# A graph network's gathered rows, weighed by VectorE with the weights in PSUM in place of SBUF

## The diff under test

A row's 14 weights are copied by VectorE from `edge` in SBUF to one of two places behind the ramp in its PSUM bank, right after the row's one-hot is built. The weighing waits for that copy and reads the weights from there. The gathered rows themselves stay in SBUF.

```diff
-                v, v_agg, s_zc, s_iota = fs("v"), fs("v_agg"), fs("zc"), fs("iota")
+                v, v_agg, s_zc, s_iota, s_weight = fs("v"), fs("v_agg"), fs("zc"), fs("iota"), fs("weight")
+
+                def weight(u):
+
+                    return ps_iota[:, P + u % 2 * JT:P + (u % 2 + 1) * JT]
...
                                 if n - 2 in starts:
                                     u = starts[n - 2]
                                     one_hot(hot[:, u % 2, :, :], A_REL, (i * rows_it + u) * JT, JT, WIN)
+                                    dve.tensor_copy(weight(u), edge[:, A_W, bass.ds((i * rows_it + u) * JT, JT)]).then_inc(s_weight, 1)
...
                                     dve.wait_ge(s_got[u % RB], i * (rows_it // RB * JT * 16) + (u // RB + 1) * JT * 16).then_inc(s_idx_free[u % RB], 1)
-                                    dve.tensor_tensor(rows[:, u % RB, :, :], rows[:, u % RB, :, :], per_edge(A_W, (i * rows_it + u) * JT, JT, F), ALU.mult).then_inc(s_wm, 1)
+                                    take(dve, s_weight)
+                                    dve.tensor_tensor(rows[:, u % RB, :, :], rows[:, u % RB, :, :], weight(u).rearrange("p (k o) -> p k o", o=1).to_broadcast([P, JT, F]), ALU.mult).then_inc(s_wm, 1)
```

## The computation

```python
def hetsann_conv(feat, src, dst, etype, edge_weight, W, Al, Ar, ...):
    h = typed_linear(feat[src], W, etype)
    h3 = h.reshape(-1, heads, out_dim)
    h_l = typed_linear(h, Al, etype).reshape(-1, heads, out_dim).sum(-1)
    h_r = typed_linear(h, Ar, etype).reshape(-1, heads, out_dim).sum(-1)
    att = jax.nn.sigmoid(jax.nn.leaky_relu(h_l + h_r, NEG_SLOPE))
    att = att * edge_weight[:, None]                      # the weighing
    msg = h3.transpose(0, 2, 1) * att[:, None, :]
    agg = jax.ops.segment_sum(msg, dst, num_segments=n_nodes)
    ...
```

## Where the time went without the edit

| | |
|---|---|
| time before, median of 3 | 4614.43 us (4612.69 to 4618.04) |
| span of the profiled execution | 4619.6 us |
| its mean granted TensorE clock | 0.857 |
| busy: PE, DVE, ACT, POOL | 3172.9, 3106.5, 1595.1, 3216.3 us |
| first gather of `fast_path(0)` | 152.6 us |
| first gather of `fast_path(1)`, its last | 2272.4 us, 3263.0 us |

### One profiled run, no edit

How to read it: one execution, slowest core, us unless ns; L and a number is a source line. 1 busy time by engine, 2 the same in 40 slices (tenths; PEclk the granted TensorE clock), 3 DMA queues, 4 the chain that set the end, 5 groups by cost and what they waited for, 6 DMA issues and landing times. The chain is left out here.

```text
span 4619.6 us, 63969 instructions
## 1 busy us (share of the span) xinstructions
PE 3172.9 (69%) x16327; PEld 1886.6 (41%) x16327; DVE 3106.5 (67%) x5197; ACT 1595.1 (35%) x3323; POOL 3216.3 (70%) x3214
## 2 busy tenths in 40 slices
PE   4577677767776777776555656555467878777897
PEld 3344445544454444544344434444232323323232
DVE  6776777767777677775545555555367877777787
ACT  3422323223232232323512112122244545555543
POOL 0577777777777777776377777777576777777464
PEclk7898988888888888888778777787689999999998
DMA  2333333333333333333322222222345656555675
GB/s 64 122 93 90 98 89 95 96 90 98 89 98 92 92 96 90 99 94 90 109 66 79 66 70 76 66 77 72 98 129 148 174 158 169 163 158 162 164 209 160
DMA packets 355351, 502.09 MB, mean 109 GB/s; under 512 B 93175, under 2 KB 215032, under 8 KB 354857
## 3 DMA queue, kind: packets, MB, share of 16 engines
q1 hardware_dynamic: 251737, 394.52, 26.2%
q0 software_dynamic: 100352, 102.96, 11.9%
q10 hardware_dynamic: 2896, 0.59, 0.1%
HBM read 290.63 MB, written 207.16 MB: 108 GB/s over the span
## 5 line engine op out<-in xcount | busy, mean ns | idle before, releaser
L834 POOL DMA_INDIRECT frows<-messages,fidx x2352 | 2292.8, 975 | 829.9 <-issue 669.6
L914 PE MATMUL fps_b<-hot_key,hot_lo 128*128 128x343 f32 x3136 | 1245.6, 504 | 415.9 <-PEq L70 409.7
L973 DVE TENSOR_TENSOR strip<-strip,fps_b 128x343 f32 x1568 | 788.9, 503 | 547.5 <-DVEq L70 532.5
L849 ACT ACTIVATE turned<-fps_t 128x512 f32<-128x512 f32 (+1 forms) x754 | 431.9, 573 | 1762.3 <-ACTq L70 1757.6
L904 PE MATMUL fps_sum<-hot,frows 128*64 128x80 f32 x4704 | 547.1, 300 | 599.9 <-PEq L70 599.9
L1173 POOL DMA_INDIRECT lrows<-messages,lidx x784 | 744.6, 950 | 287.9 <-issue 221.6
L914 PEld LDWEIGHTS fps_b<-hot_key,hot_lo 128*128 128x128 f32 x3136 | 542.5, 207 | 745.1 <-issue 697.6
L904 PEld LDWEIGHTS fps_sum<-hot,frows 128*64 128x64 f32 x4704 | 518.5, 193 | 692.3 <-issue 692.3
L943 DVE TENSOR_SCALAR hot_key<-iota_f,edge 128x343 f32<-128x343 f32 x1574 | 753.6, 479 | 0.2
L1362 ACT ACTIVATE pos<-l_c,coeff 128x896 f32<-128x896 f32 x392 | 394.6, 1007 | 550.1 <-PE l_c L1234 549.0
L1234 PE MATMUL l_c<-unit_t,unit_g 64*128 64x448 f32 x1568 | 428.0, 621 | 121.0 <-DVE acc L1162 74.3
(11 more groups left out here) (196 smaller groups left out, 1908.3 us busy)
## 6 DMA issues: line engine op xcount, KB each, us to landing
adj<-turned SPq DMA_DIRECT2D x696, 256.0 KB
edge<-adj SPq DMA_DIRECT2D x294, 448.0 KB
adj_x<-adj SPq DMA_DIRECT2D x98, 448.0 KB
frows<-messages,fidx POOLq DMA_INDIRECT x2352, 2.4
messages<-msg SPq DMA_DIRECT2D x14, 1120.0 KB, 4.6
lrows<-messages,lidx POOLq DMA_INDIRECT x784
adj<-turned SPq DMA_DIRECT2D x58, 64.0 KB
wh_g<-wh_rows SPq DMA_DIRECT2D x56, 32.0 KB, 2.0
```

The source lines that it names most:

```text
L834: pool.indirect_dma_start(rows[:, q, k, :], None, tab_l[l].ap(), bass.IndirectOffsetOnAxis(ap=idx[:, q, k:k + 1], axis=0)).then_inc(s_got[ ...
L849: act.activation(turned[j][:, 0:(b - a) * P], ps_t[j][:, 0:(b - a) * P], ACT.Copy).then_inc(s_t_free, 1)
L914: pe.matmul(ps_b[n % KB][:, 0:NT * TWIN], hot_lo[:, s % 2, k, :], hot_key[:, n % KB, :], start=True, stop=True).then_inc(s_b, 1)
L973: dve.tensor_tensor(part, part, ps_b[n % KB][:, 0:NT * TWIN].rearrange("p (h w) -> p h w", w=TWIN), ALU.add).then_inc(v, 1)
```

## Measured

The kernel now needs 0.50% less time.

| | before | after |
|---|---|---|
| time, median of 5 runs | 4614.43 us (4612.69 to 4618.04) | 4592.60 us (4591.20 to 4599.36) |
| span of the profiled execution | 4619.6 us | 4589.8 us (its own time 4592.45 us) |
| first to last gather, first stage | 2016.6 us | 1986.3 us |
| first to last gather, second stage | 990.6 us | 989.3 us |
| last gather to the end | 1356.6 us | 1356.3 us |

The ratio is 0.9950, with a 95% interval of 0.9938 to 0.9962: faster by 21.8 us between the medians.

What follows compares the result with a forecast made beforehand. GpSimd's back-to-back gathers were taken to bound the kernel where the change acts. Some 31 us from stage one and perhaps 4 us from stage two, with copies mostly in VectorE's slack, made about 34 us net: 4580 us, range 4565 to 4603.

Steps and rivals of the forecast that it cites:

- GpSimd sets the pace: Two fast-path gather stages: GpSimd never waits for a buffer, a gather every 1.25 us; stretched gathers bound any gain at 73 us.
- The second operand in PSUM frees the gathers: Weighing in both gather stages: with weights in PSUM it stops stretching gathers; its own 1.09 us stays.
- The step that carried the idea over to PSUM: The 1.31 us one-hot, one operand in PSUM and the other in SBUF, leaves its gathers at 0.94 us.
- The sizes by stage: Stage one: about 0.3 us for most of 112 rows, some 31 us; stage two: 56 rows, perhaps 4 us.
- The copies cost little: VectorE's copies of 14 numbers: about 0.2 us each, 34 us in all, inside its 294 us of slack.
- The 34 us of net gain: Whole kernel: about 34 us net from undisturbed gathers in both stages, giving 4580 us.
- the stretching that the hot-key operation causes stays: Gathers beside the hot-key operation: their stretching was expected to remain, with no size given.
- The rival: An SBUF operand still disturbs gathers, copies and waits fall on late VectorE and TensorE rows: about 4628 us; slower had 0.05.
- The forecast of 0.25 to 0.35 us: One-hot with both operands in SBUF: 168 one-hots at that stretch each give back 30 to 55 us, 4620 to 4645 us.

## Review

### Why the prediction was right, and where its sum was off

The main cause: in the two stages of gathers GpSimd waits for nobody and issues one gather every 1.25 us, and a gather that begins while VectorE works on a `tensor_tensor` with both inputs in SBUF stands still from about 0.1 us after its start until that instruction is over, and ends 0.82 us later. Weighing was such an instruction. With its weights in PSUM the time that gathers take beyond their ordinary 0.944 us where they overlap weighings (the stretch beside weighings) fell from 41.1 and 36.8 us (two profiles of before) to 2.3 and 2.2 us (two of after), all gathers together took 31.9 and 31.7 us less, and the time fell by 21.8 us in one comparison (ratio 0.9950, 0.9938 to 0.9962) and 31.1 us in another (0.9921, 0.9899 to 0.9943).

- GpSimd sets the pace: right. With 13 of 14 slices left unweighed VectorE had 145 us less to do, and the kernel took 4585.93 us, against 4589.14 us for the changed kernel beside it, which is no difference over four runs each. So far as these runs can tell, weighing costs the kernel time only through the gathers that it holds up.
- The second operand in PSUM frees the gathers: right, and shown by changing nothing else. The same instructions with the 14 weights copied to a tile in SBUF took 0.9998 of the time before (0.9986 to 1.0011), and the gathers took 974 ns on average again. Putting both operands of another operation, the one-hot of targets, in SBUF took 4690.67 us, 1.5% over the kernel before, and stretched the gathers by 109.9 us beside that operation, with 2.0 us left beside the weighings. The Trainium skill, in "SBUF — State Buffer", section "Who interferes with whom", says that a VectorE instruction with two SBUF inputs contends with a GpSimd instruction that reads SBUF, since its second input comes through a read interface that they share. The runs agree, if the gathers' reading of their indices in SBUF is what is held up; no run here separates that part of a gather.
- The step that carried the idea over to PSUM, that the one-hot of targets with one operand there leaves its gathers at 0.94 us: right, though the gather that was quoted for it, at 1009.28 us, was already running when the one-hot began at 1009.84 us, and a running gather is hardly longer even beside two inputs in SBUF. The one that counts is the next, which begins while the one-hot is at work (1009.84 to 1011.15 us) and takes 0.94 us all the same:

```profile
1010.53 0.94 POOL L834 DMA_INDIRECT frows<-messages,fidx  x1 [0.30 <-issue]
```

- The sizes by stage, 31 us for the first and 4 us for the second: near, and the first partly by luck. The first stage was 30.3 us shorter between the two profiles, and 29.3 us between the second pair. But the stretch beside weighings there was not 31 but 37 us, or 0.33 us for each of the 112 rows, and 35 us of it went; what other gathers lost brought that down to 30, and the sum had no term for it. In the second stage the stretch beside weighings was 4.2 us and all of it went, of which 1.3 us arrived (2.3 us in the second pair). There 50 of 56 weighings wait for their gather, and all but one of the 50 start 0.08 to 0.39 us after a gather did, where a weighing costs next to nothing.
- The copies cost little: right. They take 164 ns each, against the 0.2 us that was estimated. With the copies kept and the weighing reading SBUF the time was that of before (0.9998, 0.9986 to 1.0010), so copies and waits cost at most some 5 us by that interval.
- The 34 us of net gain: too large for the 21.8 us of the first comparison, nearer the 29.8 us between the two profiled spans and the 31.1 us of the second comparison. Two things were mis-sized. First, the sum was read from one execution of before that was slower than the timed ones. Its span of 4619.6 us is already 5.2 us over their median time, and a time is longer than its span (4592.45 us against 4589.8 after the change), so that execution stood about 8 us above the median (an estimate from these numbers), which makes up the 8 us between 29.8 and 21.8. In which instructions the timed runs of before were faster is open, as none of them was profiled; over 25 later runs the same kernel took 4606.93 to 4628.18 us. Second, nothing was to be taken back: "the stretching that the hot-key operation causes stays". Gathers of over 0.97 us that overlap a hot-key operation but no weighing lost 30.1 us before and 33.7 us after, 3.6 us more. Whether the change causes that is not shown: the sum was 34 us also where the copies were kept and nothing was gained, 29 us with the copies in SBUF. In the first profile after, each gather took 3 ns more on top, 7 us in all; in the second it did not. Whether those 7 us explain the rest of the difference between the two comparisons is open.
- The rival, no help from one operand in PSUM and a net loss from the copies at 4628 us: ruled out on both counts. With one operand in PSUM the stretch beside weighings all but vanished (2.3 and 2.2 us), and the copies without that benefit left the time at 4618.78 us, beside 4620.28 us for the kernel before.

### What to carry to other kernels

Where GpSimd issues gathers back to back and paces a stage, look at single gathers in the timeline and not only at their mean: where one is longer than the rest and ends a fixed time after some VectorE instruction (0.82 us here), that names the culprit. If both of that instruction's inputs lie in SBUF, move one to PSUM, even through a copy of a few numbers (here 14, in 164 ns); the instruction itself gets no faster, and need not. While GpSimd is the slower one, shortening such an instruction is worth something only through the gathers that it no longer holds up. This was tried on two fp32 `tensor_tensor` operations.

### What the runs showed of the hardware that was not expected

The cost of a collision depends on the moment, and not only on how long the two overlap. In the profile of before, sorted by how long after the latest gather's start a weighing began (the 24 weighings at other moments are left out):

| weighing begins after the gather's start | weighings | next gather longer by, before | the same, after |
|---|---|---|---|
| 0 to 0.37 us | 82 | 0.00 us | 0.00 us (96) |
| 0.50 to 0.62 us | 29 | 0.28 us | 0.00 us (30) |
| 0.62 to 0.75 us | 13 | 0.39 us | 0.00 us (6) |
| 1.00 to 1.12 us | 20 | 0.74 us | 0.00 us (14) |

A gather that is already running is hardly longer (0.00 to 0.02 us in those four rows). The next one, due 1.25 us after it, ends 0.82 to 0.85 us after the weighing, on average over each of the last three rows, so it stands still from some 0.1 us after its own start (944 ns less 0.82 us) until that instruction is over. A 1.09 us weighing that starts early enough is done by then and is free: the 94 of 168 weighings of before that waited over 0.2 us for their gathered rows mostly start early in the rhythm (73 of them within 0.37 us of a gather's start) and cost 8.4 us together, the other 74 cost 33.2 us. That is also why the 1.31 us one-hot, which waits for no gather and falls anywhere, cost 0.65 us each, where the weighings cost 0.24 us each (41.1 / 168): length and moment together, far out of proportion to the 20% more length. At equal moments the one-hot cost only its 0.23 us of extra length more: 0.51 us against 0.28 from 0.50 to 0.62 us, and 0.98 us against 0.74 from 1.00 to 1.12 us. The rest of the difference lies in the moments: 57 of the 168 one-hots begin within 0.37 us of a gather's start, against 82 of the weighings. The forecast of 0.25 to 0.35 us had taken over the weighing's price.

A gather that has only just begun is caught too: in the kernel with two SBUF inputs for the one-hot, six of the eight gathers that had run for at most 0.05 us when a one-hot began were 1.20 to 1.23 us longer, and the 25 that had run for 0.28 to 0.37 us were no longer at all.

Two whole tiles in SBUF are not the only way to stretch a gather. The hot-key operation reads one tile from SBUF (`iota_f`, 128x343) with two numbers per partition from `edge`, and in the profile of before 334 of the 1212 gathers that overlap it but no weighing took over 0.97 us, against one of the 864 that overlap neither. The 30 to 34 us beside it, in each profile of before and after, are the largest part of what is left. No run here changes that operation, so what makes it collide is open.
